# Causal mask of an attention phase: from products on TensorE to additions on VectorE in the scores' bank

### What does this kernel compute?

```python
attn = jnp.einsum('bhtd,bhsd->bhts', q, k) * scale
causal = jnp.triu(jnp.ones((t, t), dtype=bool), k=1)
attn = jnp.where(causal, -jnp.inf, attn)
attn = jax.nn.softmax(attn, axis=-1)
out = jnp.einsum('bhts,bhsd->bhtd', attn, v)
```

### What was edited?

The fourth product of each piece and its two bf16 operands are gone, and the third pass now closes the accumulation. Once a unit's scores are there, VectorE adds the float32 mask to the diagonal block of each piece, in place in the PSUM bank, signals a semaphore, waits on that same semaphore, and goes on to the row maxima as before.

```diff
             def scores(b, p, u):
...
                 for h, i, c0 in UNITS[u]:
                     keys = (i + 1) * P
                     for n, (a, c) in enumerate(PASSES):
-                        pe.matmul(bank[:, c0:c0 + keys], kq[:, p % 2, 1 + h, a, i * P:(i + 1) * P],
-                                  kq[:, p % 2, 0, c, 0:keys], start=(n == 0), stop=False)
-                    mm = pe.matmul(bank[:, c0 + i * P:c0 + keys], ident_bf[:], causal_bf[:], start=False, stop=True)
+                        mm = pe.matmul(bank[:, c0:c0 + keys], kq[:, p % 2, 1 + h, a, i * P:(i + 1) * P],
+                                       kq[:, p % 2, 0, c, 0:keys], start=(n == 0), stop=(n == 2))
                 mm.then_inc(scores_ready, 1)
...
             def row_max(b, p, u):
                 g = b * (NP * NU) + p * NU + u
                 dve.wait_ge(scores_ready, g + 1)
+                for h, i, c0 in UNITS[u]:
+                    diagonal = s_ps[(p * NU + u) % 2][:, c0 + i * P:c0 + (i + 1) * P]
+                    add = dve.tensor_tensor(diagonal, diagonal, mask_in[:, 1, :], ALU.add)
+                add.then_inc(masked, 1)
+                dve.wait_ge(masked, g + 1)
                 for n, (h, i, c0) in enumerate(UNITS[u]):
                     mx = dve.tensor_reduce(neg_max[:, u, n:n + 1], s_ps[(p * NU + u) % 2][:, c0:c0 + (i + 1) * P],
                                            AX_X, ALU.max, negate=True)
...
             dve.wait_ge(masks_loaded, 16)
-            dve.tensor_copy(ident_bf[:], mask_in[:, 0, :]).then_inc(masks_ready, 1)
-            dve.tensor_copy(causal_bf[:], mask_in[:, 1, :]).then_inc(masks_ready, 1)
```

More of the change, by code:

```diff
@@ L109, in attention_phase @@
         mask_in = sb("mask_in", [P, 2, P])
-        ident_bf = sb("ident_bf", [P, P], BF16)
-        causal_bf = sb("causal_bf", [P, P], BF16)
         eps_t = sb("eps_t", [P, NT])
@@ L174, in attention_phase @@
         w_lo = sem("w_lo")
-        masks_ready = sem("masks_ready")
+        masked = sem("masked")
         pool_consts = sem("pool_consts")
@@ L481, in _ @@
             transpose_xn(0, 0, lambda k: ring[k % 2])
-            pe.wait_ge(masks_ready, 2)
             pe.wait_ge(w_lo, 2)
```

### What does the profiler show before the change?

One profiled execution on the slowest core, in us unless ns is written; L12 is line 12 of the kernel. 1 busy time (PEld: TensorE's weight loads), 2 busy tenths in 40 slices (PEclk: granted clock), 3 DMA queues, 4 the chain that ended last, 5 costly groups with the idle time before them and its releaser, 6 DMA issues. The chain is left out here.

```text
span 2373.7 us, 46868 instructions
## 1 busy us (share of the span) xinstructions
PE 2243.2 (95%) x13826; PEld 1920.4 (81%) x13827; DVE 1432.0 (60%) x3462; ACT 1440.9 (61%) x3610; POOL 943.8 (40%) x986
## 2 busy tenths in 40 slices
PE   5999999999999999999999949999999999989998
PEld 4888888888888888888888747888788888878886
DVE  5677677777677767766766637533344444356555
ACT  4777777777777777777777723433355555434443
POOL 3444444444344444444444300666500000166664
PEclk9999999999999999999999969999999999999999
DMA  4222322332232233223223221644333333345554
GB/s 124 74 68 71 88 62 66 85 87 71 66 85 66 71 84 88 65 63 88 71 66 84 81 65 63 206 159 155 126 98 102 104 104 102 115 118 148 136 145 106
DMA packets 181190, 226.99 MB, mean 96 GB/s; under 512 B 20113, under 2 KB 141970, under 8 KB 181138
## 3 DMA queue, kind: packets, MB, share of 16 engines
q1 hardware_dynamic: 158626, 176.50, 26.6%
q0 software_dynamic: 22512, 49.83, 8.0%
HBM read 90.46 MB, written 85.46 MB: 74 GB/s over the span
## 5 line engine op out<-in xcount | busy, mean ns | idle before, releaser
L884 POOL TENSOR_TENSOR kq<-roped,kq 128x512 fp32r<-128x512 f32 x192 | 247.6, 1290 | 386.4 <-ACT kq L504 386.4
L356 PE MATMUL s_ps<-kq 128*128 128x512 f32 (+3 forms) x1536 | 328.2, 337 | 28.3 <-POOL kq L884 28.3
L878 POOL TENSOR_TENSOR roped<-rope_c,wq_in 128x512 f32<-128x512 f32 x192 | 248.4, 1294 | 243.1 <-DMA wq_in<-rope_s 199.9
L511 ACT ACTIVATE probs<-s_ps,neg_max 128x512 f32<-128x512 f32 (+3 forms) x512 | 268.2, 533 | 85.4 <-DVE neg_max L678 82.9
L672 DVE TENSOR_TENSOR pT<-t_ps,pT 128x512 fp32r<-128x512 f32 (+3 forms) x512 | 230.5, 481 | 136.0 <-ACT pT L504 135.1
L382 PEld LDWEIGHTS o_ps<-pT,v_split 128*128 128x128 f32 x1536 | 246.7, 191 | 53.6 <-DVE pT L672 17.8
L356 PEld LDWEIGHTS s_ps<-kq 128*128 128x128 f32 x1536 | 238.9, 192 | 53.7 <-issue 36.9
L382 PE MATMUL o_ps<-pT,v_split 128*128 128x512 f32 (+3 forms) x1536 | 271.0, 326 | 4.6 <-DVE pT L672 2.6
L504 ACT ACTIVATE pT<-t_ps 128x512 fp32r<-128x512 f32 (+3 forms) x512 | 202.0, 435 | 108.0 <-PE t_ps L368 106.4
L520 ACT ACTIVATE probs<-probs,row_inv 128x512 f32<-128x512 f32 (+3 forms) x512 | 265.4, 559 | 2.3 <-DVE row_inv L686 1.9
L678 DVE TENSOR_REDUCE neg_max<-s_ps 128x1 f32<-128x512 f32 (+3 forms) x512 | 230.5, 481 | 22.2 <-PE s_ps L358 21.0
(11 more groups left out here) (173 smaller groups left out, 4232.6 us busy)
## 6 DMA issues: line engine op xcount, KB each, us to landing
wq_in<-rope_s SPq DMA_DIRECT2D x384, 128.0 KB, 2.3
expert_rows<-filler SPq DMA_DIRECT2D x136, 128.0 KB, 2.0
rows_in<-expert_rows SPq DMA_DIRECT2D x136, 128.0 KB, 2.0
expert_results<-e_y SPq DMA_DIRECT2D x136, 128.0 KB, 1.7
x_in<-_attn_hidden_states_dram SPq DMA_DIRECT2D x16, 512.0 KB, 4.2
x_res<-_attn_hidden_states_dram SPq DMA_DIRECT2D x16, 512.0 KB, 5.5
out_dram<-yn SPq DMA_DIRECT2D x16, 512.0 KB, 3.5
xn<-wkv_in SPq DMA_DIRECT2D x16, 512.0 KB, 3.4
```

The lines of the kernel that those rows point to most:

```text
L356: pe.matmul(bank[:, c0:c0 + keys], kq[:, p % 2, 1 + h, a, i * P:(i + 1) * P], kq[:, p % 2, 0, c, 0:keys], start=(n == 0), stop=False)
L511: ex = act.activation(probs[:, u, c0:c0 + keys], s_ps[(p * NU + u) % 2][:, c0:c0 + keys], ACT.Exp, bias=neg_max[:, u, n:n + 1], accum_out= ...
L878: pool.tensor_tensor(roped[:, r, :], rope_c[:, r, :], rope_swapped[:, r, :], ALU.add).then_inc(rope_sum, 1)
L884: pool.tensor_tensor(kq[:, parity, j, LO, :], roped[:, r, :], kq[:, parity, j, HI, :].bitcast(F32), ALU.subtract).then_inc(kq_lo, 1)
```

### How long did it take before?

| | |
|---|---|
| time, median of 3 runs | 2378.14 us (2376.05 to 2383.29) |
| profiled execution, its own time | 2375.24 us |
| its span in the trace | 2373.7 us |
| TensorE busy (products) | 2243.2 us, 95% |
| TensorE busy (weight loads, beside the products) | 1920.4 us, 81% |
| VectorE busy | 1432.0 us, 60% |
| ScalarE busy | 1440.9 us, 61% |
| GpSimd busy | 943.8 us, 40% |
| granted clock of TensorE, mean | 0.982 of full speed |

### What was expected?

The prediction took TensorE as the attention phase's bound: 56 us from removed mask products less 29 us given back makes 27 us faster, less 2 us before a key wait, giving 2353 us, range 2322 to 2388.

### What happened to the run time?

New time over old: 1.0304, so slower.

The changed kernel takes 2448.23 us (median of 4 runs, 2445.28 to 2451.21), against 2377.10 us beside it: ratio 1.0304, 95% interval 1.0278 to 1.0330. It is 71 us slower. The profiled execution's span is 2443.7 us, TensorE's mean granted clock 0.983.

A forecast was written before the change was run, and what follows sets the result against it.

The forecast's parts named there:

- 29 us of new waits: Tight places, above all pairs with value rows and layer-norm statistics, were to give back about 0.45 us per pair, 29 us.
- 2 us ahead of the keys: On TensorE, time of the last product not recovered before a key wait: 2 us off the gain.
- The bound: In the attention phase, about 1,400 us, TensorE was taken as the bound, busy 171.5 of 176 us against VectorE's 124.3.
- The price of a product: Each mask product was taken to hold TensorE for roughly 0.11 us, so 512 were worth 56 us at most.
- The additions themselves: VectorE's 512 additions of 128x128, 0.28 us each, with their wait: 2.5 us per pair, about 160 us in all.
- That most of it hides: VectorE, some 83% busy and still below TensorE, was to hide most of the about 160 us of added work.
- The wait for the additions: VectorE's wait before the maximum, counted within unit growth of about 0.38 us (one piece) or 0.58 us (two).
- The counter-case: Added 0.58 us per two-piece unit lands on the maximum-to-transposed-probabilities chain: over 1.2 us per pair, near 2398 us; slower: 0.22.

### Why was the prediction wrong?

It forecast a gain of 25 us: 56 us from the 512 mask products taken off TensorE, less 29 us of new waits and 2 us ahead of the keys. The kernel became 71 us slower.

**Main cause.** VectorE's additions stand between the scores and the row maximum, and what hangs on the maximum comes back to TensorE through ScalarE and VectorE: the exponential, the transposed probabilities, their high part, which ScalarE copies out of the bank, and their low part, which VectorE computes. They lengthen this chain in every pair. With the additions removed and no mask applied the kernel took 2368.0 us, with them 2448.2: they cost 80 us, 1.25 us per pair of heads. With products and additions both in, it took 2450.4 us, 76 us over the kernel before, so beside the additions the 512 products made no difference that can be seen.

**The bound was misread: this step failed first.** The prediction took TensorE, busy in 171.5 of 176 us, as what sets the time, so that work taken from it counts in full. Taking away all 512 products and adding nothing gave 8 us (ratio 0.9965, 0.9953 to 0.9977), so this term was 48 us too large. TensorE's busy time in the same stretch fell only to 168.0 us, and its waits for VectorE's low parts rose from 10.1 to 21.3 us. Read from these waits, the pace was set by the chain from maximum to exponential to high part to low part, which returns the one PSUM bank of the transposes: TensorE arrived earlier and waited. That it is this bank is not tested by a run of its own, with a second bank for instance. The Trainium skill, page Perfetto Trace Analysis, section Identifying the Most-Contended Engine, says that the busy share of matmuls is not a good measure of how close TensorE is to its limit, because they are pipelined, and points to the FLOPs done against the peak and to the busy share of the weight loads instead. Here the weight loads were busy 146.1 of 176 us, 83%, where the products showed 97%, and the 8 us agree that the 97% was not a sign of a bound.

**The price of a product was mis-sized.** The prediction took 0.11 us each, by setting 0.76 us behind a 512-column piece with its mask product against about 0.64 us for the three products alone, a length that its rows do not show. Without the mask product the shortest such distance was 0.69 us, and a unit of two pieces went from 1.06 to 0.86 us. From these an estimate is 3 x 0.20 + 2 x 0.07 = 0.74 us per pair, 47 us in all instead of 56. This hardly mattered, as 8 us came out.

**The additions themselves were sized about right.** The prediction gave 2.5 us more VectorE work per pair. In the trace the maxima start 0.33 us behind the first addition in the two units of one piece and 0.52 us in the three of two, 2.22 us per pair.

**That most of it hides was wrong.** The argument was that VectorE would be 83% busy (it was 76%), less than TensorE, and so has room; it allowed 0.45 us per pair, 29 us, where 80 were measured. It looked for the loss above all in the pairs with value rows and layer-norm statistics, but pairs of all four kinds in a batch lost, 0.6 to 1.5 us each. The room was real, but not where the additions stand. Eight additions per pair, placed ahead of the low part of an attention output where VectorE idled, took the kernel without a mask from 2368.0 to 2378.5 us. Directly behind the maxima they made it 2398.4, and directly ahead of them 2472.5 (in these two, single additions were stretched by GpSimd, to means of 0.45 and 0.40 us). The form without that stretching, ahead of the maxima with one operand in PSUM, the sum written to SBUF and no wait for it, took 2416.4 us. A late maximum holds the exponential, whose wait grew from 61.9 us in the kernel before to 166.1 in the changed one, and through ScalarE's queue everything behind it.

**The wait for the additions was sized about right in length, but it was not hidden either.** The prediction gave it about 0.1 us per unit. Without the wait and with the sum written to SBUF each maximum started 0.12 to 0.13 us sooner, and the additions cost 48 us instead of 80. The other 32 us belong to the wait and the write into the bank together.

**The counter-case was the right mechanism with too small a time.** The prediction named the chain from maximum to exponential to transposed probabilities, at over 1.2 us per pair, as the strongest way to a slower kernel. The additions cost 1.25 us. The prediction put that end near 2398 us because it set 0.9 us per pair saved on TensorE against it; saved were 0.13 us (20.86 to 20.73 us per pair).

### What carries over to other kernels?

An engine that shows 97% busy beside short waits may be held by a loop through the others: take the work away in a run of its own, or look whether its rounds are paced by a buffer that another engine returns, before counting the time saved. Work that moves to an engine with room must be put where that engine idles; ahead of a value that the next engine waits for, over half of its length showed up in the time here (80 of 64 x 2.22 = 142 us), and in a gap little (10.5 us). A two-step operation on one engine with a wait between the steps is priced by the distance between starts: here 0.33 us for an addition whose own spacing is 0.20.

### What did the runs show of the hardware?

A 128x128 addition of VectorE with both inputs in SBUF took 0.28 us alone and up to 1.38 us while GpSimd was at a 128x512 operation of its own; the additions held this way ended 0.15 us behind GpSimd. With one operand in PSUM the mean was 0.28 us, beside GpSimd or not. Where the additions were under way first, GpSimd's operation took 1.87 us in the mean instead of 1.29. The Trainium skill, page SBUF — State Buffer, section Who interferes with whom, says that a VectorE instruction with two SBUF inputs contends with a GpSimd instruction that reads SBUF. The traces agree, with 1.11 us beside a GpSimd operation that reads SBUF against 0.28 us elsewhere.

Two additions of VectorE in a row started 0.20 us apart, though each lasted 0.29 us. With a wait of VectorE for the addition's end ahead of the maximum, the maximum started 0.33 us behind it.
